# Last mixture of experts: tiles that gather their own rows and put their outputs by token and choice

## The chip, the cores and the metric

The kernel runs on one core of one Trainium2 chip. Its time is the device time of one launch in microseconds, and the figure quoted for it is the median of repeated runs: 1644.35 us over 3 runs (1640.96 to 1646.49) for the kernel before. One further execution was recorded by the profiler. It took 1644.5 us, of which 1642.5 us lie between the first and the last instruction (the span), and every row quoted below comes from it.

## The reference

Two transformer layers over 4 sequences of 512 tokens with 256 channels, in float32: attention, a mixture of 8 experts, a second attention with 16 heads of 16 channels, and a second mixture of 16 experts. Only the last one matters here. Over its input, normalised per token, it computes:

```python
def _L1_ffn_ref(hidden_states, gate_w, w1, w3, w2):
    E, TOP_K = 16, 2
    x = hidden_states.reshape(-1, H)          # 2048 tokens of 256
    probs = jax.nn.softmax(x @ gate_w, axis=-1)
    topk_w, topk_i = jax.lax.top_k(probs, TOP_K)
    topk_w = topk_w / jnp.sum(topk_w, axis=-1, keepdims=True)
    combine = combine.at[jnp.arange(T)[:, None], topk_i].add(topk_w)
    for e in range(E):
        gate_act = jax.nn.silu(x @ w1[e])     # 256 -> 176
        up = x @ w3[e]
        y = gate_act * up @ w2[e]             # 176 -> 256
        out = out + combine[:, e:e + 1] * y
...
x = x + _L1_ffn_ref(_layernorm(x, axis=-1), L1_ffn_gate_w, L1_ffn_w1, L1_ffn_w3, L1_ffn_w2)
```

Each token needs only the two experts that it chose, so the kernel computes 4096 rows (2048 tokens, 2 choices) and not 2048 times 16.

## The kernel before

The program is written by hand, phase after phase. A phase is a block with a short program for each engine, the engines meet at its end, and inside it they are ordered by semaphores alone: there is no scheduler, so what stands in a function is the order on each engine. The activations stay in one tile `x_sb` (`all_x` in the trace), 128 partitions by 16 token tiles by 256.

Products are taken in two parts. `split_matmul` (L46 to L51) multiplies high and low parts of both operands in three passes, so each operand is first split into a rounded copy (ScalarE) and the remainder (VectorE, or GpSimd in other phases).

The part that is changed is the last mixture, and it has four phases:

- `layernorm_phase` (L137), called for the fourth time. Its SyncE program starts the loads of the router and of all expert weights, 8.7 MB (L1584 to L1590). VectorE takes the statistics of the four sequences, ScalarE normalises (`normalize`, L222) into `xn`, TensorE transposes, and ScalarE and VectorE write the two parts of the transposed rows. In this one call `xn` has a place for each of the four sequences (`places = BATCH`, L153). In the other three it has two, and ScalarE then waits for a place's transposes before it writes it again (L224).
- `route1_phase` (L1593). TensorE makes the router logits, ScalarE copies them out, VectorE works out the softmax, the two best experts of each token, and with two sets of counting matmuls the slot of each choice: the choices are sorted by expert, each expert starts at a multiple of 128, and there are 48 tiles of 128 slots, 6144 for 4096 choices. `slot_of` holds the slot of each token and choice, `experts_of` the expert of each tile.
- `experts1_phase` (L1755). ScalarE and VectorE split all weights in 12 pieces (L1892, L1923): 4 of the up weights, 128 by 2816, and 8 of the down weights, by 1024. Meanwhile GpSimd scatters the normalised rows to their slots in the DRAM array `slot_rows` with 32 indirect DMAs (L1809), one for each token tile and choice. TensorE waits for all splits. SyncE waits for all scatters (L1829) and then runs the ring: it loads each tile of 128 slots (L1819) and stores each tile of outputs to `slot_outs` (L1827), four places each. For a tile, TensorE transposes the rows, multiplies up, transposes, multiplies down, and works on neighbouring tiles in one step.
- `combine1_phase` (L1945). GpSimd gathers the outputs back by token with 32 indirect DMAs (L1958), VectorE adds them with their shares (L1969), and SyncE stores each sequence (L1976).

Slots that no choice fills have to hold something finite, so a small phase far ahead of all this, `begin_zero_rows` (L1558), fills `slot_rows` with zeros: a memset on GpSimd and a 6 MB transfer from SyncE, between the first attention and the second layer norm.

## Time and profile before

| | before |
|---|---|
| median of 3 runs | 1644.35 us |
| profiled execution | 1644.5 us |
| its span | 1642.5 us |
| mean granted TensorE clock | 0.927 |
| TensorE busy (matmul), VectorE, ScalarE, GpSimd | 83%, 66%, 54%, 33% |
| layer norm of the last mixture begins | 1362.2 us |
| routing begins | 1383.0 us |
| splitting and scatter begin | 1411.6 us |
| first tile's rows in two parts | 1470.2 us |
| last outputs stored from | 1590.8 us |
| gathers for the sums begin | 1593.7 us |
| last instruction ends | 1642.5 us |

The shares are averages over stages that are bound by different engines, so they say little on the last mixture. The lower part of the table is read instead from the order of time on each engine. Rows are of these kinds: a row of the timeline has the start in us, the duration, the engine, the line, the operation with output and inputs, a count, and in brackets how long the engine had been idle and what ended that. A row of the groups has the busy time, the mean in ns of one, and the idle time ahead. A row of one line has the count, then minimum, median and maximum in ns, and the first and last start. PEclk, or the column behind the busy times in a row of stretches, is the granted clock as a share of 2.4 GHz.

### The profile page before, as it was taken

Reading aid. Unit: us, or ns where it says so; the run is one execution under the profiler, and the core shown is the slowest. Engines: PE = TensorE matmul, PEld = TensorE weight load, DVE = VectorE, ACT = ScalarE, POOL = GpSimd, SP = SyncE. Lnnn points to the kernel's source line nnn. Section 1 sums busy time; section 2 is a strip of 40 time slices with the busy share of each in tenths; the row PEclk is TensorE's granted clock in tenths of the full one; section 3 lists DMA queues with packets and bytes.
Section 4 is the critical chain, followed back from the end, with each engine's and each line's share of the span. In section 5 each row is a group of like instructions: output and inputs, shape, how many; then the busy total and the mean of one; then the engine's idle time right before and its main releaser. Section 6 shows DMA issues by size and latency. Waiting matters only on the chain. (4 is left out here: it accounts for less than half of the span.)

```text
span 1642.5 us, 29847 instructions
## 1 busy us (share of the span) xinstructions
PE 1368.1 (83%) x9203; PEld 1211.1 (74%) x9235; DVE 1078.6 (66%) x2892; ACT 891.9 (54%) x2257; POOL 545.9 (33%) x766
## 2 busy tenths in 40 slices
PE   3899999999999999995899977599999995029970
PEld 3799989898989899984799976377777773018860
DVE  6576767676767777675455564598999984804433
ACT  5455556565656556554344445587777764415530
POOL 4132323132232323220566632344444440550016
PEclk9899999999999999997999997799999996559985
DMA  3000000000000000005100002844445307023324
GB/s 126 19 3 1 21 1 19 0 19 0 19 0 19 0 19 0 1 1 171 36 27 26 0 26 83 174 52 52 51 52 65 37 1 212 29 97 109 105 87 137
DMA packets 75036, 77.77 MB, mean 47 GB/s; under 512 B 6448, under 2 KB 71136, under 8 KB 74976
## 3 DMA queue, kind: packets, MB, share of 16 engines
q1 hardware_dynamic: 71136, 66.52, 17.5%
q0 software_dynamic: 3840, 10.49, 2.2%
q8 instruction: 32, 0.52, 0.1%
q14 instruction: 28, 0.23, 0.0%
HBM read 51.82 MB, written 25.17 MB: 47 GB/s over the span
## 5 line engine op out<-in xcount | busy, mean ns | idle before, releaser
L448 POOL TENSOR_TENSOR l0a_probs<-l0a_probs,a_inverse 128x128 f32<-128x128 f32 x64 | 25.6, 400 | 513.1 <-DVE a_inverse L755 513.1
L657 ACT ACTIVATE l0a_probs<-a_score,a_shift 128x128 f32<-128x128 f32 (+3 forms) x256 | 134.2, 526 | 70.1 <-DVE a_shift L750 64.2
L1397 ACT ACTIVATE a_probs<-a_score,a_shift 128x128 f32<-128x128 f32 (+3 forms) x256 | 134.4, 528 | 53.5 <-DVE a_shift L1466 53.5
L745 DVE CUSTOM_DVE_ANT_0 a_score<-a_score,l0c_causal_row 128x128 f32<-128x128 f32 (+3 forms) x256 | 123.3, 502 | 4.2 <-PE a_score L51 1.6
L1477 DVE TENSOR_TENSOR a_pT_lo<-a_turn,a_pT_hi 128x384 fp32r<-128x384 f32 (+1 forms) x192 | 111.9, 594 | 18.1 <-ACT a_pT_hi L1408 17.7
L763 DVE TENSOR_TENSOR a_pT_lo<-a_turn,a_pT_hi 128x384 fp32r<-128x384 f32 (+1 forms) x192 | 114.9, 599 | 13.5 <-ACT a_pT_hi L667 12.0
L1462 DVE TENSOR_REDUCE a_peak<-a_score 128x1 f32<-128x128 f32 (+3 forms) x256 | 118.7, 484 | 4.3 <-PE a_score L1311 4.3
L667 ACT CAST a_pT_hi<-a_turn 128x384 fp32r<-128x384 f32 (+1 forms) x192 | 97.3, 511 | 42.0 <-PE a_turn L538 41.2
L1296 POOL TENSOR_SCALAR a_probs<-a_probs,a_inverse 128x256 f32<-128x256 f32 (+2 forms) x192 | 109.9, 590 | 0.0
L450 POOL TENSOR_SCALAR l0a_probs<-l0a_probs,a_inverse 128x256 f32<-128x256 f32 (+2 forms) x192 | 109.4, 588 | 0.0
L1319 PE MATMUL a_turn<-all_ident,a_probs 128*128 128x128 f32 x640 | 105.0, 280 | 3.0 <-DVE a_pT_lo L1477 1.8
L538 PE MATMUL a_turn<-l0c_to_order,l0a_probs 128*128 128x128 f32 x640 | 101.9, 274 | 5.9 <-POOL l0a_probs L450 5.9
L911 POOL TENSOR_TENSOR m_hT_lo<-m_square,m_hT_hi 128x512 fp32r<-128x512 f32 x64 | 81.5, 1295 | 74.2 <-ACT m_hT_hi L1007 74.2
L1408 ACT CAST a_pT_hi<-a_turn 128x384 fp32r<-128x384 f32 (+1 forms) x192 | 92.6, 524 | 21.5 <-PE a_turn L1319 21.5
L718 DVE SCALAR_TENSOR_TENSOR a_qT_lo<-a_proj,a_bias_all,a_qT_hi 128x256 fp32r<-128x256 f32 x128 | 56.0, 479 | 60.8 <-ACT a_qT_hi L641 60.8
L49 PE MATMUL a_score<-a_kT_hi,a_qT_hi 128*128 128x128 f32 (+3 forms) x256 | 93.8, 366 | 1.8 <-DVE a_qT_lo L718 1.8
L538 PEld LDWEIGHTS a_turn<-l0c_to_order,l0a_probs 128*128 128x128 f32 x640 | 79.2, 140 | 21.7 <-POOL l0a_probs L450 6.7
L641 ACT ACTIVATE a_qT_hi<-a_proj,a_bias_all 128x256 fp32r<-128x256 f32 x128 | 53.8, 472 | 69.3 <-PE a_proj L51 69.3
L1002 ACT ACTIVATE m_relu<-m_up 128x512 f32<-128x512 f32 x64 | 38.1, 599 | 95.0 <-PE m_up L51 95.0
L49 PE MATMUL a_proj<-a_wv_hi,l_xnT_hi 128*128 128x256 f32 x256 | 78.1, 305 | 7.4 <-DVE a_kT_lo L718 6.8
L49 PE MATMUL a_out<-a_pT_hi,a_v_hi 128*128 128x512 f32 (+3 forms) x256 | 80.3, 314 | 4.3 <-DVE a_pT_lo L763 4.2
L49 PE MATMUL a_out<-a_pT_hi,a_placed_hi 128*128 128x512 f32 (+3 forms) x256 | 83.1, 325 | 0.0
(285 smaller groups left out, 4965.4 us busy)
## 6 DMA issues: line engine op xcount, KB each, us to landing
l_qs<-qk_parts SPq DMA_DIRECT2D x56, 128.0 KB, 4.7
l_ks<-qk_parts SPq DMA_DIRECT2D x56, 128.0 KB, 9.0
slot_rows<-all_zero_row SPq DMA_DIRECT2D x1, 6144.0 KB, 19.5
qk_parts<-p_parts SPq DMA_DIRECT2D x16, 384.0 KB, 2.6
e_rows<-slot_rows SPq DMA_DIRECT2D x48, 128.0 KB, 2.0
slot_outs<-e_outs SPq DMA_DIRECT2D x48, 128.0 KB, 1.7
l1f_w_lo<-in_L_ffn_w_dram SPq DMA_DIRECT2D x4, 1408.0 KB, 11.5
all_x<-in_L_attn_x_dram SPq DMA_DIRECT2D x4, 512.0 KB, 5.6
```

The source lines that it names most:

```text
L49: pe.matmul(out, sh, mh, start=start, stop=False)
L450: last = pool.tensor_scalar(rows, rows, by, 1.0, ALU.mult, ALU.mult)
L538: last = pe.transpose(turn_bank[group % 2][:, col:col + P], probs[u % 2][:, TRI[i] + k * P:TRI[i] + (k + 1) * P], to_order[:, :])
L657: last = act.activation(probs[u % 2][:, TRI[i]:TRI[i] + (i + 1) * P], score_bank[bank][:, col:col + (i + 1) * P], ACT.Exp, bias=shift[:, u ...
L667: act.copy(pT[0][:, at:at + width], turn_bank[group % 2][:, 0:width]).then_inc(turn_high, 1)
L745: last = dve.tensor_tensor_reduce(out=rows, in0=rows, in1=causal_row[:, SEQ - (i + 1) * P:], scale=1.0, scalar=LOWEST, op0=ALU.add, op1=AL ...
L763: dve.tensor_tensor(pT[1][:, at:at + width], turn_bank[group % 2][:, 0:width], f32(pT[0][:, at:at + width]), ALU.subtract).then_inc(turn_r ...
L1296: last = pool.tensor_scalar(rows, rows, by, 1.0, ALU.mult, ALU.mult)
L1319: last = pe.transpose(turn_bank[group][:, col:col + P], probs[v % 4][:, TRI[i] + k * P:TRI[i] + (k + 1) * P], ident[:, :])
L1397: last = act.activation(probs[u % 4][:, TRI[i]:TRI[i] + (i + 1) * P], score_bank[bank][:, col:col + (i + 1) * P], ACT.Exp, bias=shift[:, u ...
L1462: last = dve.reduce_max(peak[:, u % 4, c:c + 1], score_bank[bank][:, col:col + (i + 1) * P], AX.X)
L1477: dve.tensor_tensor(pT[v % 2][1][:, at:at + width], turn_bank[group][:, 0:width], f32(pT[v % 2][0][:, at:at + width]), ALU.subtract).then_ ...
```

## The change

Nothing is scattered ahead of the experts any more. The pieces:

- The layer norm stores its normalised rows to a DRAM array `token_rows` in token order, one 512 KB transfer for each sequence, issued by SyncE behind the weight loads. `xn` has two places now, so ScalarE waits for the transfer of sequence 0 before it writes sequence 2, and for that of sequence 1 before sequence 3.
- The routing inverts the map from choice to slot. For each of the 32 choice tiles it marks in bf16 which row (128) and which tile (48) each choice has, and 32 matmuls sum two codes into a table with a row for each slot: the choice tile, and the row in it. From the table VectorE makes `put_at` (token and choice of each slot, or a place of its own past the real ones where the slot is empty) and `gather_at` (`put_at` modulo 2048, the token).
- The up weights are split inside the routing phase, two of four pieces ahead of the logits' copies and two later, the last of them at the end of VectorE's routing program.
- In the expert phase GpSimd issues everything: a gather of a tile's 128 rows from `token_rows` and a put of a tile's 128 output rows to `choice_outs`, in turn, 48 of each. SyncE has nothing to do there.
- The sums read `choice_outs` with 8 plain transfers of 512 KB from SyncE.
- `begin_zero_rows` is gone.
- Semaphores in the first phase are merged, and the functions take the number of experts and the hidden width from an object, which changes no instruction elsewhere.

The diff, cut to these parts:

```diff
+            if rows_dram is not None:
+                for b in range(BATCH):
+                    sp.wait_ge(xn_ready, batches + b + 1)
+                    sp.dma_start(rows_dram[b * SEQ:(b + 1) * SEQ, :].rearrange("(t p) d -> p t d", p=P),
+                                 xn[:, b % places, :, :]).then_inc(rows_stored[b % places], 16)
+                for i in range(places):
+                    sp.wait_ge(rows_stored[i], 16 * BATCH // places)
...
+                    if rows_dram is not None:
+                        act.wait_ge(rows_stored[b % places], 16 * (b // places))
...
-def begin_zero_rows(nc, zero_row, rows_dram, rows_zeroed):
...
-            pool.memset(zero_row[:, :, :], 0.0).then_inc(zero_ready, 1)
-
-        @block.sync
-        def _(sp):
-            sp.wait_ge(zero_ready, 1)
-            sp.dma_start(rows_dram.rearrange("(s p) d -> p s d", p=P),
-                         zero_row[:, :, :].to_broadcast([P, SLOT_TILES, DM])).then_inc(rows_zeroed, 16)
...
+    def up_pieces(self, high):
+        for e in range(0, self.mix.experts, CUT):
+            yield high[:, e:e + CUT], self.up[:, e:e + CUT]
+
+    def down_pieces(self, high):
+        for e in range(0, self.mix.experts, CUT):
+            for k, rows in enumerate(self.mix.hidden_rows):
+                yield high[rows, e:e + CUT, k], self.down[rows, e:e + CUT, k]
...
+            pe.wait_ge(codes_marked, 1)
+            pe.wait_ge(rows_coded, 1)
+            for c in range(CHOICES):
+                if c % (CHOICES // ROW_CUTS) == 0:
+                    pe.wait_ge(row_marked, c // (CHOICES // ROW_CUTS) + 1)
+                last = pe.matmul(table_bank[:, 0:2 * SLOTS], row_hit[:, c, :], marks[:, c, :, :].rearrange("p a s -> p (a s)"),
+                                 start=c == 0, stop=c == CHOICES - 1)
+            last.then_inc(table_ready, 1)
...
+            act.wait_ge(loads.up_loaded, loads.up_count)
+            high_pieces(pieces[:EARLY])
             for b in range(BATCH):
                 act.wait_ge(logits_made, b + 1)
-                act.copy(logits_T[:, b * SEQ:(b + 1) * SEQ], made_bank[b][0:E1, :]).then_inc(logits_copied, 1)
+                if b >= 2:
+                    act.wait_ge(logits_ready, b - 1)
+                act.copy(logits_T[:, b % 2, :], made_bank[b][0:EX, :]).then_inc(logits_copied, 1)
             act.wait_ge(shifted, 1)
             act.activation(probs[:, :, :], probs[:, :, :], ACT.Exp).then_inc(exp_ready, 1)
+            high_pieces(pieces[EARLY:])
+            act.wait_ge(tile_marked, 1)
+            act.wait_ge(tables_ready, TABLES + 1)
+            act.activation(marks[:, :, 1, :], tile_hit[:, :, :], ACT.Identity, scale=row_code[:, 0:1]).then_inc(rows_coded, 1)
...
-            dve.tensor_copy(slot_of[:, :, :], slot_f[:, :, :])
...
+            mine(dve.tensor_copy(slot_i[:, :], slot_f[:, :]))
+            dve.tensor_scalar(part_i[:, 0, :], slot_i[:, :], 7, None, ALU.logical_shift_right)
+            mine(dve.tensor_scalar(part_i[:, 1, :], slot_i[:, :], P - 1, None, ALU.bitwise_and))
+            mine(dve.tensor_copy(part_f[:, :, :], part_i[:, :, :]))
+
+            dve.tensor_tensor(tile_hit[:, :, :], across(tile_ids[:, :], CHOICES, SLOTS), down(part_f[:, 0, :], CHOICES, SLOTS),
+                              ALU.is_equal).then_inc(tile_marked, 1)
+            dve.wait_ge(tile_marked, 1)
+            dve.tensor_tensor(marks[:, :, 0, :], tile_hit[:, :, :], down(choice_code[:, :], CHOICES, SLOTS), ALU.mult).then_inc(codes_marked, 1)
+            for c in range(0, CHOICES, CHOICES // ROW_CUTS):
+                n = CHOICES // ROW_CUTS
+                dve.tensor_tensor(row_hit[:, c:c + n, :], across(row_ids[:, :], n, P), down(part_f[:, 1, c:c + n], n, P),
+                                  ALU.is_equal).then_inc(row_marked, 1)
...
+            dve.wait_ge(table_ready, 1)
+            mine(dve.tensor_copy(table[:, :, :], table_bank[:, 0:2 * SLOTS].rearrange("p (a s) -> p a s", a=2)))
+            dve.scalar_tensor_tensor(put_f[:, 0, :], table[:, 0, :], float(P), table[:, 1, :], ALU.mult, ALU.add)
+            mine(dve.scalar_tensor_tensor(put_f[:, 1, :], table[:, 0, :], 0.0, own_row[:, :], ALU.is_equal, ALU.mult))
+            mine(dve.scalar_tensor_tensor(to.put_at[:, :], put_f[:, 0, :], float(NOWHERE), put_f[:, 1, :], ALU.add, ALU.add))
+            mine(dve.tensor_scalar(to.gather_at[:, :], to.put_at[:, :], TOKENS - 1, None, ALU.bitwise_and))
+            low_pieces(pieces[EARLY:], EARLY)
...
+            def gather(s):
+                if s >= RING:
+                    pool.wait_ge(x_turned, s - RING + 1)
+                pool.indirect_dma_start(rows[:, s % RING, :], None, rows_dram[:, :],
+                                        bass.IndirectOffsetOnAxis(ap=to.gather_at[:, s:s + 1], axis=0)).then_inc(loaded[s % RING], 16)
+
+            def put(s):
+                pool.wait_ge(out_ready, s + 1)
+                pool.indirect_dma_start(outs_dram[:, :], bass.IndirectOffsetOnAxis(ap=to.put_at[:, s:s + 1], axis=0),
+                                        outs[:, s % RING, :], None).then_inc(stored[s % RING], 16)
+
+            gather(0)
             for i in range(2):
                 pool.memset(h[:, i, :], 0.0).then_inc(padded, 1)
-            pool.wait_ge(rows_zeroed, 16)
-            for t in range(TILES):
-                for j in range(2):
-                    pool.indirect_dma_start(rows_dram[:, :], bass.IndirectOffsetOnAxis(ap=slot_of[:, j, t:t + 1], axis=0),
-                                            xn[:, t, :], None).then_inc(scattered, 16)
-            pool.wait_ge(scattered, 16 * 2 * TILES)
-
-        @block.sync
-        def _(sp):
-            def load(q, r):
-                s = RING1 * q + r
-                if past(s, RING1):
-                    sp.wait_ge(x_turned, s - RING1 + 1)
-                sp.dma_start(rows[:, r % RING1, :], rows_dram[bass.ds(s * P, P), :]).then_inc(loaded[r % RING1], 16)
-
-            def tile_step(q, r):
-                s = RING1 * q + r
-                if exists(s + RING1) and not (isinstance(s, int) and s < 0):
-                    load(q, r + RING1)
-                if exists(s - 2):
-                    sp.wait_ge(out_ready, s - 1)
-                    sp.dma_start(outs_dram[bass.ds((s - 2) * P, P), :], outs[:, (r - 2) % RING1, :]).then_inc(stored[(r - 2) % RING1], 16)
-
-            sp.wait_ge(scattered, 16 * 2 * TILES)
-            for r in range(RING1):
-                load(0, r)
-            run(sp, tile_step)
-            for i in range(RING1):
-                sp.wait_ge(stored[i], 16 * STEPS)
+            for s in range(1, RING):
+                gather(s)
+            for s in range(SLOTS):
+                if s + RING < SLOTS:
+                    gather(s + RING)
+                if s >= 2:
+                    put(s - 2)
+            put(SLOTS - 2)
+            put(SLOTS - 1)
+            for i in range(RING):
+                pool.wait_ge(stored[i], 16 * STEPS)
...
-            pe.wait_ge(w_split, len(list(pieces())))
-            pe.wait_ge(padded, 2)
+            pe.wait_ge(up_split, len(list(loads.up_pieces(up[0]))))
...
+            act.wait_ge(loads.down_loaded, 16 * 2)
+            for high, low in pieces:
+                act.copy(high, f32(low)).then_inc(down_done, 1)
...
-        @block.gpsimd
-        def _(pool):
-            for t in range(TILES):
-                for j in range(2):
-                    pool.indirect_dma_start(picked[:, j, t, :], None, outs_dram[:, :],
-                                            bass.IndirectOffsetOnAxis(ap=slot_of[:, j, t:t + 1], axis=0)).then_inc(gathered[t // BT], 16)
...
-                sp.wait_ge(added, BT * (b + 1))
-                sp.dma_start(out_dram[b].rearrange("(t p) d -> p t d", p=P), x_sb[:, b * BT:(b + 1) * BT, :]).then_inc(stored, 16)
-            sp.wait_ge(stored, 16 * BATCH)
+                for j in range(2):
+                    at = j * TOKENS + b * SEQ
+                    sp.dma_start(picked[:, b, j, :, :], outs_dram[at:at + SEQ, :].rearrange("(t p) d -> p t d", p=P)).then_inc(loaded[b], 16)
+            if out_dram is not None:
+                for b in range(BATCH):
+                    sp.wait_ge(added, BT * (2 * b + 2))
+                    sp.dma_start(out_dram[b].rearrange("(t p) d -> p t d", p=P), x_sb[:, b * BT:(b + 1) * BT, :]).then_inc(stored, 16)
+                sp.wait_ge(stored, 16 * BATCH)
 
...
-            begin_zero_rows(nc, zero_row, rows_dram, rows_zeroed)
```

On SyncE, from the start of the last layer norm, this stood before (`l1f_w_lo` are the raw expert weights, `e_rows` the ring of the expert phase, L142 ends the layer norm):

```order
L1585 DMA l1f_router<-in_L_ffn_gate_w_dram 128x2x16
L1588 DMA l1f_w_lo<-in_L_ffn_w_dram 128x16x176 x4
L1589 DMA l1f_w_lo<-in_L_ffn_w_dram 128x16x256
L1590 DMA l1f_w_lo<-in_L_ffn_w_dram 48x16x256
L142 UNCONDITIONAL_BRANCH
L1813 UNCONDITIONAL_BRANCH
L1819 DMA e_rows<-slot_rows 128x256 x7
```

and this stands there now:

```order
L1584 DMA l1f_router<-in_L_ffn_gate_w_dram 128x2x16
L1588 DMA l1f_up_lo<-in_L_ffn_w_dram 128x16x176 x4
L1592 DMA l1f_down_lo<-in_L_ffn_w_dram 128x16x256
L1592 DMA l1f_down_lo<-in_L_ffn_w_dram 48x16x256
L165 DMA token_rows<-ln_xn 128x4x256 x4
L142 UNCONDITIONAL_BRANCH
L2048 UNCONDITIONAL_BRANCH
L2053 DMA l1mc_picked<-choice_outs 128x4x256 x8
```

Four stores have come in behind the weights, still inside the layer norm, and the ring of the expert phase has gone from this queue.

On GpSimd, from the end of the routing (`l1me_h` is the hidden tile), before:

```order
L1596 UNCONDITIONAL_BRANCH
L1802 UNCONDITIONAL_BRANCH
L1805 MEMSET e_h 128x256 x2
L1809 DMA slot_rows<-l1f_xn,all_slot_of 6144x256 x32
L1758 UNCONDITIONAL_BRANCH
L1954 UNCONDITIONAL_BRANCH
L1958 DMA c_picked<-slot_outs,all_slot_of 128x256 x32
```

and now:

```order
L1889 UNCONDITIONAL_BRANCH
L1894 DMA l1me_rows<-token_rows,l1f_gather_at 128x256
L1904 MEMSET l1me_h 128x256 x2
L1894 DMA l1me_rows<-token_rows,l1f_gather_at 128x256 x6
L1899 DMA choice_outs<-l1me_outs,l1f_put_at 10368x256
L1894 DMA l1me_rows<-token_rows,l1f_gather_at 128x256
L1899 DMA choice_outs<-l1me_outs,l1f_put_at 10368x256
```

The two blocks of 32 indirect DMAs have become one alternation of 96 beside the matmuls.

On VectorE, at the end of the routing (`l1mr_` are tiles of the routing phase), before:

```order
L1740 CAST all_slot_of<-r_slot_f 128x32
L1742 TENSOR_TENSOR r_ended<-r_tile_ids,r_tiles_to 128x768
L1744 TENSOR_REDUCE r_expert_f<-r_ended 128x48
L1745 TENSOR_SCALAR r_expert_f<-r_expert_f 128x48
L1749 COPY r_packed<-r_expert_f 128x12
L1751 SCALAR_TENSOR_TENSOR r_packed<-r_expert_f,r_packed 128x12 x5
L1752 CAST all_experts_of<-r_packed 128x12
```

and now, where the rows from L1827 to L1837 are the six that stood there before:

```order
L1818 TENSOR_TENSOR l1mr_tile_hit<-l1mr_tile_ids,l1mr_part_f 128x1536
L1821 TENSOR_TENSOR l1mr_marks<-l1mr_tile_hit,l1mr_choice_code 128x32x48
L1824 TENSOR_TENSOR l1mr_row_hit<-l1mr_row_ids,l1mr_part_f 128x1024 x4
L1827 TENSOR_TENSOR l1mr_ended<-l1mr_tile_ids,l1mr_tiles_to 128x768
...
L1837 CAST l1f_experts_of<-l1mr_packed 128x12
L1840 COPY l1mr_table<-l1mr_table_bank 128x96
L1841 SCALAR_TENSOR_TENSOR l1mr_put_f<-l1mr_table 128x48
L1842 SCALAR_TENSOR_TENSOR l1mr_put_f<-l1mr_table,l1mr_own_row 128x48
L1843 SCALAR_TENSOR_TENSOR l1f_put_at<-l1mr_put_f 128x48
L1844 TENSOR_SCALAR l1f_gather_at<-l1f_put_at 128x48
L1764 TENSOR_TENSOR l1f_up_lo<-l1f_up_lo,l1w_up_hi 128x2816 x2
```

Six wide instructions have come in ahead of the tile experts, five narrow ones and two pieces of the weights behind them.

## Rows read from the trace of the kernel before

**Rows 1.** The page, its first line.

```profile
span 1642.5 us, 29847 instructions
```

**Rows 2.** Groups by line and shape, 1411 to 1470 us, the splitting pieces.

```profile
L1923 DVE TENSOR_TENSOR l1f_w_lo<-l1f_w_lo,l1f_w_hi 128x2816 fp32r<-128x2816 f32 x4 | 12.1, 3087 | 2.8 <-ACT l1f_w_hi L1892 2.8
L1892 ACT CAST l1f_w_hi<-l1f_w_lo 128x2816 fp32r<-128x2816 f32 x4 | 9.9, 2534 | 17.8 <-PEq L1596 17.8
L1923 DVE TENSOR_TENSOR l1f_w_lo<-l1f_w_lo,l1f_w_hi 128x1024 fp32r<-128x1024 f32 x4 | 4.8, 1209 | 0.0
...
L1892 ACT CAST l1f_w_hi<-l1f_w_lo 128x1024 fp32r<-128x1024 f32 x4 | 4.2, 1039 | 0.0
```

**Rows 3.** One line, the scatters of the expert phase.

```profile
L1809 POOL DMA_INDIRECT slot_rows<-l1f_xn,all_slot_of x32: 956/960/5366, 1412.5 to 1464.5; - x32
```

**Rows 4.** The order of time on VectorE, head of the expert phase.

```profile
1414.23 21.17 DVE L1923 TENSOR_TENSOR l1f_w_lo<-l1f_w_lo,l1f_w_hi 128x2816 fp32r<-128x2816 f32 x12 [2.85 <-ACT l1f_w_hi L1892]
1470.16 0.42 DVE L1930 TENSOR_TENSOR e_xT_lo<-e_x,e_xT_hi 128x256 fp32r<-128x256 f32 x1 [34.76 <-ACT e_xT_hi L1900]
```

**Rows 5.** Stretches: length, busy us of PE, PEld, DVE, ACT, POOL, PEclk, DMA share, GB/s.

```profile
1500.00:1540.00 40.00, 40.00 (x263) 35.34 (x261) 18.28 (x49) 20.67 (x64) 0.00 (x0) 1.00 0.33 105
```

**Rows 6.** One line, the stores of output tiles.

```profile
L1827 SPq DMA_DIRECT2D slot_outs<-e_outs x48: 332/350/366, 1477.4 to 1590.8; - x48
```

**Rows 7.** One line, the gathers for the sums.

```profile
L1958 POOL DMA_INDIRECT c_picked<-slot_outs,all_slot_of x32: 942/946/1124, 1593.7 to 1633.1; - x32
```

**Rows 8.** The order of time on VectorE, the last sums.

```profile
1635.84 3.38 DVE L1969 SCALAR_TENSOR_TENSOR all_x<-c_picked,all_share,all_x 128x256 f32<-128x256 f32 x8 [6.86 <-DMA c_picked<-slot_outs,all_slot_of]
```

**Rows 9.** The order of time on GpSimd, then VectorE, around the zero rows.

```profile
755.69 0.31 POOL L1567 MEMSET all_zero_row<- 128x256 f32 x1 [11.11 <-POOLq L366]
...
756.87 1.41 DVE L176 BATCH_NORM_STATS2 ln_stats<-all_x 128x6 f32<-128x256 f32 x4 [1.46 <-PEq L1560]
```

**Rows 10.** The order of time on SyncE, the last weight load.

```profile
1378.33 4.22 SPq L1590 DMA_DIRECT2D l1f_w_lo<-in_L_ffn_w_dram  x1
```

**Rows 11.** DMA issues: tiles, queue, count, KB each, median us to landing.

```profile
out_dram<-all_x SPq DMA_DIRECT2D x4, 512.0 KB, 3.2
...
l1f_w_lo<-in_L_ffn_w_dram SPq DMA_DIRECT2D x1, 768.0 KB, 15.5
slot_rows<-l1f_xn,all_slot_of POOLq DMA_INDIRECT x32, 2.4
...
l0a_bias_rows<-in_L_attn_bq_dram SPq DMA_DIRECT2D x1, 8.0 KB, 4.9
```

**Rows 12.** The order of time on ScalarE, sequence 2 is normalised.

```profile
1370.40 2.07 ACT L228 ACTIVATE l1f_xn<-all_x,ln_offset,ln_rstd 128x256 f32<-128x256 f32 x4
```

**Rows 13.** The order of time on VectorE, end of the layer norm and the routing.

```profile
1380.58 0.69 DVE L199 TENSOR_TENSOR l1f_xnT_lo<-ln_turned,l1f_xnT_hi 128x512 fp32r<-128x512 f32 x1 [0.16 <-ACT l1f_xnT_hi L235]
1383.05 0.10 DVE L1695 MEMSET r_expert_f<- 128x54 f32 x1 [1.78 <-PEq L142]
...
1392.53 0.42 DVE L1703 TENSOR_REDUCE r_stat<-r_logit 128x16 f32<-128x256 f32 x1 [8.22 <-PE r_logit L1654]
...
1403.46 0.42 DVE L1728 TENSOR_TENSOR r_square<-r_count,r_full 128x256 f32<-128x256 f32 x1 [2.58 <-PE r_count L1664]
...
1407.77 0.95 DVE L1742 TENSOR_TENSOR r_ended<-r_tile_ids,r_tiles_to 128x768 f32<-128x768 f32 x1
...
1411.21 0.17 DVE L1752 CAST all_experts_of<-r_packed 128x12 int32<-128x12 f32 x1
```

**Rows 14.** The order of time on GpSimd, two scatters beside the weight splits.

```profile
1427.47 5.37 POOL L1809 DMA_INDIRECT slot_rows<-l1f_xn,all_slot_of  x1 [0.30 <-issue]
1433.14 1.97 POOL L1809 DMA_INDIRECT slot_rows<-l1f_xn,all_slot_of  x1 [0.30 <-issue]
```

**Rows 15.** One line, the first loads of x, and their landing.

```profile
L92 SPq DMA_DIRECT2D all_x<-in_L_attn_x_dram x4: 442/496/507, 0.8 to 2.4; - x4
...
DMA to landing us min/median/max: 3.4/5.6/7.4
```

373 lines of the change are left out of this document (203 added, 170 removed).

## The prediction

> **What bounds the kernel now.** I read the page's first line, for the span of 1642.5 us [rows 1], then the chain of waits, then the order of time on each engine over the last 280 us, phase by phase. The reader should see that no engine bounds the last mixture as a whole. Its four phases have four limits.
>
> In the sums, GpSimd is the limit. It issues 32 gathers from 1593.7 to 1633.1 [rows 7], 1.27 us each, and VectorE's last eight sums come behind them at 1635.84 for 3.38 us [rows 8]. In the head of the expert phase it is GpSimd again. Its 32 scatters start from 1412.5 to 1464.5 [rows 3]. The first remainder of a tile's rows starts at 1470.16, and VectorE had ended the weight splits 34.76 us before [rows 4]. In the tile loop it is TensorE, busy for 40.00 of 40.00 us at the full clock [rows 5], at (1590.8 - 1477.4) / 47 = 2.41 us a tile [rows 6]. In the routing it is VectorE's chain, 1383.05 to 1411.38 [rows 13]. The layer norm ends where SyncE has issued its last weight load, 1378.33 + 4.22 = 1382.55, 1.3 us after VectorE's last instruction [rows 10, 13].
>
> **The zero rows go.** Their memset starts at 755.69 and the layer norm at 756.87 [rows 9]. Without the phase the norm takes the memset's place: -1.1 us, bounds 0 and -1.2. The 6 MB transfer lay beside work without transfers and gives nothing more.
>
> **The layer norm waits for its own stores.** The stores of rows stand on SyncE behind the weights, so the first is issued no sooner than 1382.55. The last weight load, issued at 1378.33, lands 15.5 us later, at 1393.8 [rows 10, 11]. An 8 KB bias issued behind other loads took 4.9 us to land, where 512 KB with nothing ahead took 3.2 [rows 11]: a transfer on this queue stands in line. The four first loads of x give the cost of one 512 KB transfer in line: the first lands at 0.8 + 3.4, the last at 2.4 + 7.4, so (9.8 - 4.2) / 3 = 1.9 us [rows 15]. Hence store 0 lands at 1393.8 + 1.9 = 1395.7. ScalarE's normalising of sequence 2, which began at 1370.40 [rows 12], waits for it. From there to the end of VectorE's last remainder, 1380.58 + 0.69, were 10.9 us [rows 12, 13]. Store 1 lands at 1397.6, before sequence 3 needs it, and the last stores land beside the transposes. So the phase ends at 1406.6 in place of 1382.55: +24.1. Lower bound: the stores overtake the weights, the first lands at 1382.55 + 3.2 = 1385.8, and the phase costs +14.1. Upper bound: the first takes a whole 3.2 us behind the weights, +25.4. I take 24.1, since the bias row is nearest to a small transfer behind big ones.
>
> The Trainium skill, "DMA: Bandwidth & Descriptors", section "Queues, rings and completion order", says that each DMA engine takes descriptors in ring order and that a semaphore's increment lands only after every earlier write of that engine. By that rule the cost is the upper case, about 24; with overtaking it would be 14.
>
> **The routing grows.** Wide VectorE instructions cost 0.95 us at 768 columns [rows 13], 1.21 at 1024 and 3.09 at 2816 [rows 2], so 1.05 ns a column and 1.75 us at 1536.
> - ScalarE splits two up pieces, 2 x 2.53 us [rows 2], ahead of the logits' copies. They end 5.3 us into the phase, while TensorE makes logits for most of the 9.5 us up to VectorE's first read (1392.53 [rows 13]), so they are hidden. But the third and fourth copy now also wait until TensorE has transposed the first two, which it does only after all logits. That puts about two short copies behind its last matmul: +1.0, bounds 0 and +5.1 (both pieces bare).
> - Four small ones move behind the hits and into VectorE's 2.58 us wait for the counts [rows 13]: -0.5.
> - Slot to row and tile, four narrow ones for one: +0.7.
> - Tile marks and codes, 2 x 1.75: +3.5. Row marks, 4 x 1.21: +4.8. ScalarE's codes (about 1.4 us) and the 32 matmuls lie beside these and beside the 3.6 us from the tile ends to the tile experts (1407.77 to 1411.38 [rows 13]).
> - Table to addresses, five narrow ones: +1.1.
> - Two up pieces at the end of the program, with nothing beside them: 2 x 3.09 = +6.2.
>
> Sum +16.8. Lower bound +12, if writing bf16 halves half of the wide ones. Upper bound +21.
>
> **The head of the expert phase shrinks.** It was 1470.16 - 1411.38 = 58.8 us. Now: 0.3 for the change of phase, 1.04 for ScalarE's first down piece, then VectorE's eight, 8 x 1.21 [rows 2], less 0.2 of overlap: 10.8. That is -48.0. The first gather (about 1 us to issue, 2.4 to land [rows 11]) lies beside it. What is late next is the second gather. While VectorE split pieces of 1024 columns, two scatters took 5.37 and 1.97 us, one after the other [rows 14]. At that pace gather 1 is issued some 7.5 us in and lands in time for tile 1. If it is held until the splits end, tile 1 comes 4 us late: that is the upper bound, and 0 my value.
>
> The Trainium skill, "SBUF — State Buffer", section "Who interferes with whom", says that a VectorE instruction with two SBUF inputs shuts out a GpSimd instruction that reads SBUF, and that one with a single SBUF input does not. The two rows agree on the first half. On the second, the loop's VectorE instructions each read one operand from PSUM, so by the rule GpSimd is undisturbed in the loop.
>
> **The loop gets a second pacemaker.** GpSimd issues a gather and a put for each tile: 2 x 1.27 = 2.54 us [rows 7] against TensorE's 2.41. Behind a put that waits for the outputs stands the next gather. Over 44 steps that have both, GpSimd falls back 44 x 0.13 = 5.7 us. A gather is asked for four tiles ahead, 9.6 us, of which issue and landing take 3.4 (0.96 [rows 3] and 2.4), so 6 us of lag stops nothing. In the last four steps only puts are left and most of the lag is made up. I take +1.5, bounds 0 and +15 (rival 2). A last put that is issued slowly and lands in 2.4 adds +1.0 to the end of the phase.
>
> **The sums.** They took 1642.5 - 1593.7 = 48.8 us. Eight loads of 512 KB land 3.4 + 7 x 1.9 = 16.7 us after the first issue [rows 15]. VectorE's sums of the first three sequences lie beside them. The last sequence's take 3.4 [rows 8], and its store 3.2 to land [rows 11]: 23.4 with a tenth for the wait. -25.4, bounds -22 (loads a fourth slower) and -27 (VectorE sets the pace).
>
> **Sum.** -1.1 + 24.1 + 16.8 - 48.0 + 1.5 + 1.0 - 25.4 = -31.1 us. The profiled execution took 1644.5, within 0.2 of the median of the runs. Forecast: **1613 us**.
>
> **The rivals.**
> 1. *The stores are not held by the weights.* They write to DRAM while the weights read it, and each engine may have room. The layer norm then costs 10 less: 1603. Against it speaks the bias row. Chance 0.15.
> 2. *GpSimd sets the pace of the loop, a little.* Each of the 96 waits on a semaphore, which the gathers of before did not. At 2.9 us a pair the lag is 44 x 0.49 = 21.6 us; less the 6 of room, +15 in place of +1.5: 1627. For it: 2.54 is already above 2.41. Chance 0.15.
> 3. *GpSimd's descriptors are slowed by VectorE inside the loop, and the kernel is slower.* The scatters of before, part of them beside VectorE's splits, averaged (1464.5 - 1412.5) / 31 = 1.68 us [rows 3]. Two of those make 3.36 a tile: 44 x 0.95 - 6 = +36, and the forecast turns to 1648. That is about the point from which it decides: at 3.6 a pair, 1658, slower than before; with two like those of rows 14 in each tile, 7.3 us, far slower. The place is GpSimd's line of gathers and puts, with TensorE waiting for rows. Against it: beside the sums, which also ran on VectorE, the gathers stayed at 946 ns in the median and 1124 at most [rows 7]. By the skill's rule above it does not happen either, and the time stays 1613. Chance 0.10.
>
> My forecast has 0.60. The likeliest case alone runs from 1606 to 1621. The range is 1600 to 1630: it takes in rivals 1 and 2 and leaves out rival 3 and both outer corners. What can be told from no change is some 0.3% (4.9 us). Faster: 0.60 + 0.15 + 0.15 less 0.02 for corners = 0.88. Within: 0.03. Slower: 0.09.
>
> **What the changed profile would show.** ScalarE idle for some 25 us in the last layer norm, ended by the DMA of `token_rows`: if the idle is near 15, step two is wrong. The routing near 45 us. From its end to the first tile's remainder 11 us. In the loop TensorE is busy nearly throughout and GpSimd too. If TensorE's transposes of rows wait for the gathers, rival 2 or 3 is at work, and the mean of a GpSimd DMA tells which. The last phase lasts near 23 us with DMAs as what VectorE waits for. A loop pitch above 2.8 us would make the forecast wrong.

## The result, and the profile after

| | before | after |
|---|---|---|
| median | 1644.96 us (4 runs, 1640.96 to 1646.49) | 1618.43 us (4 runs, 1617.06 to 1620.58) |
| span of the profiled execution | 1642.5 us | 1616.5 us |

The ratio is 0.9844, with a 95% interval of 0.9823 to 0.9864. The forecast was 1613 with a range of 1600 to 1630. The time lies inside, but 5 us above the forecast, and one step of the sum, the sixth row below, was short by more than that.

The stages, from the first instruction of each in the order of time:

| stage | before | after | change | predicted |
|---|---|---|---|---|
| up to the last layer norm | 1362.2 | 1360.9 | -1.3 | -1.1 |
| layer norm | 20.8 | 44.5 | +23.7 | +24.1 |
| routing | 28.7 | 44.7 | +16.0 | +16.8 |
| head, to the first remainder of rows | 58.5 | 10.2 | -48.3 | -48.0 |
| tile loop, to the last output's issue | 120.6 | 123.5 | +2.9 | +1.5 |
| last output's issue to the sums' first transfer | 2.9 | 10.8 | **+7.9** | **+1.0** |
| sums | 48.8 | 21.9 | -26.9 | -25.4 |
| sum | | | -26.0 | -31.1 |

The rows of after that answer to those of before, in the order of the stages. First VectorE where the zero rows were, the row that answers to [rows 9]:

```profile
756.73 0.43 DVE L180 BATCH_NORM_STATS2 ln_stats<-all_x 128x6 f32<-128x256 f32 x1 [0.33 <-PEq L372]
```

VectorE stands idle there for 0.33 us, where it stood for 1.46. That is the 1.1 us of this step. The -1.3 in the table is not its measure, since in the kernel after and its variants the last layer norm begins anywhere from 1358.0 to 1364.9 us for the same work.

Next the order of time (start in us, duration, engine, line, operation, count, and the idle time ahead with what ended it) on ScalarE and SyncE in the layer norm, with the transfer's group (KB each, median us from issue to landing):

```profile
1394.21 2.07 ACT L234 ACTIVATE ln_xn<-all_x,ln_offset,ln_rstd 128x256 f32<-128x256 f32 x4 [25.02 <-DMA token_rows<-ln_xn]
...
1372.31 8.40 SPq L1592 DMA_DIRECT2D l1f_down_lo<-in_L_ffn_w_dram  x2
1380.76 20.09 SPq L165 DMA_DIRECT2D token_rows<-ln_xn  x4
...
token_rows<-ln_xn SPq DMA_DIRECT2D x4, 512.0 KB, 7.4
```

ScalarE's idle time ahead of the third sequence, nothing worth naming in [rows 12], is now 25.02 us and ends with the landing of a store. SyncE comes to its first store at 1380.76, behind the last weight load.

Then VectorE in the routing and in the head of the expert phase, to be held against [rows 13, 4]:

```profile
1415.73 0.42 DVE L1776 TENSOR_REDUCE l1mr_stat<-l1mr_logit_bank 128x16 f32<-128x256 f32 x1 [1.50 <-PE l1mr_logit_bank L1697]
...
1426.12 0.42 DVE L1801 TENSOR_TENSOR l1mr_square<-l1mr_count_bank,l1mr_full 128x256 f32<-128x256 f32 x1 [1.90 <-PE l1mr_count_bank L1708]
...
1431.08 1.76 DVE L1818 TENSOR_TENSOR l1mr_tile_hit<-l1mr_tile_ids,l1mr_part_f 128x1536 bf16<-128x1536 f32 x1
1432.87 1.76 DVE L1821 TENSOR_TENSOR l1mr_marks<-l1mr_tile_hit,l1mr_choice_code 128x1536 bf16<-128x1536 bf16 x1
1434.55 4.62 DVE L1824 TENSOR_TENSOR l1mr_row_hit<-l1mr_row_ids,l1mr_part_f 128x1024 bf16<-128x1024 f32 x4
...
1443.72 6.09 DVE L1764 TENSOR_TENSOR l1f_up_lo<-l1f_up_lo,l1w_up_hi 128x2816 fp32r<-128x2816 f32 x2
1451.19 9.16 DVE L2005 TENSOR_TENSOR l1f_down_lo<-l1f_down_lo,l1w_down_hi 128x1024 fp32r<-128x1024 f32 x8 [1.37 <-ACT l1w_down_hi L1974]
1460.28 0.74 DVE L2012 TENSOR_TENSOR l1me_xT_lo<-l1me_x,l1me_xT_hi 128x256 fp32r<-128x256 f32 x2
```

The added wide instructions cost what their columns said, and the first remainder of rows follows the splits at once. In [rows 4] it came 34.76 us behind them.

The loop is read by GpSimd's first put and by the pitch of one VectorE instruction a tile. That line is shown in two stretches (count, then ns minimum, median, maximum, first and last start):

```profile
1468.45 1.01 POOL L1899 DMA_INDIRECT choice_outs<-l1me_outs,l1f_put_at  x1 [3.72 <-ACT l1me_outs L1997]
...
L2012 DVE TENSOR_TENSOR l1me_xT_lo<-l1me_x,l1me_xT_hi x24: 414/425/426, 1463.9 to 1520.1; 128x256 fp32r<-128x256 f32 x24
...
L2012 DVE TENSOR_TENSOR l1me_xT_lo<-l1me_x,l1me_xT_hi x22: 424/425/427, 1522.6 to 1576.5; 128x256 fp32r<-128x256 f32 x22
```

The first 24 come every (1520.1 - 1463.9) / 23 = 2.44 us, the last 22 every (1576.5 - 1522.6) / 21 = 2.57 us. So the loop runs at one pace for its first half and at another for its second. The first put waited 3.72 us for the outputs of tile 0, and the gather for tile 7, which stands behind it, is issued at 1469.76, 6.2 us ahead of that tile's remainder.

Last the end of the expert phase. The order of time on GpSimd, one line of the phase's end (L1853, the drain of GpSimd's queue), the chain of waits at the start of the sums (start, us, what), and VectorE's sums:

```profile
1583.76 0.97 POOL L1899 DMA_INDIRECT choice_outs<-l1me_outs,l1f_put_at  x1 [0.30 <-ACT l1me_outs L1997]
...
L1853 POOLq DRAIN  x1: 7903/7903/7903, 1586.5 to 1586.5; - x1
...
1594.60 0.36 SPq L2053
...
1595.01 4.89 DMA l1mc_picked<-choice_outs
...
1599.93 13.25 DVE L2045 SCALAR_TENSOR_TENSOR all_x<-l1mc_picked,l1f_share,all_x 128x256 f32<-128x256 f32 x32 [18.18 <-DMA l1mc_picked<-choice_outs]
```

The last put is issued at 1583.76 and has landed when the drain starts at 1586.5. The drain lasts 7.90 us, and the sums' first transfer is issued 0.2 us after it has ended. VectorE then adds 32 times without a stop, where it waited for gathers before [rows 7, 8]. In the kernel before, GpSimd had the expert phase's drain early, beside the first steps of the tile loop, and SyncE's plain stores [rows 6] ended the phase:

```profile
L1758 POOLq DRAIN  x1: 2677/2677/2677, 1467.1 to 1467.1; - x1
```

### The profile page after: what moved, and what is told of

The parts are those of the page before. It is cut to its first block and busy times, and to the rows that moved or that the text cites. A ratio compares the mean times of both kernels' runs of the same rounds, so it can differ in the third digit from the quotient of the medians.

```text
span 1616.5 us, 29673 instructions
## 1 busy us (share of the span) xinstructions
PE 1373.0 (85%) x9235; PEld 1214.9 (75%) x9267; DVE 1088.5 (67%) x2906; ACT 893.3 (55%) x2258; POOL 570.9 (35%) x801
## 5 line engine op out<-in xcount | busy, mean ns | idle before, releaser
L263 PE MATMUL ln_turned<-all_ident,ln_xn 128*128 128x128 f32 x128 | 30.3, 414 | 70.1 <-DVE l1f_xnT_lo L203 28.7
```

## The experiments

The theories after the result were three. The tail is GpSimd's drain, and the drain is priced by the number of indirect transfers since the last one: 2.68 us after 32, 7.90 us after 96, both 0.082 to 0.084 us each. The loop's second half is paced by GpSimd's pair of gather and put. The layer norm's 24 us are landings that stand in line on SyncE's queue. All changes below are made to the changed kernel. The profiled executions of these variants begin the last layer norm at 1358 to 1365 us although the work ahead of it is the same, so verdicts rest on the lengths of stages first and on medians second.

**The sums moved into the expert phase's block.**

```diff
+        spare = f32(loads.up[:, :, :, :]).rearrange("p e k n -> p (e k n)")[:, 0:2 * TILES * DM]
...
+        @block.sync                       # in experts_phase
+        def _(sp):
+            for i in range(RING):
+                sp.wait_ge(stored[i], 16 * STEPS)
+            ...                           # the loads, and VectorE's sums, of combine_phase
...
-            combine_phase(nc, mix, x_sb, to, outs_dram, out)
```

> The sums are moved into the block of the expert phase: SyncE waits there for the last puts and then loads the sixteen half megabytes of chosen rows (into the memory of the up weights, which are used up by then), VectorE adds and SyncE stores, all with the same instructions as before; only the end of a phase between the last put and the sums is gone. Theory D (the 10.8 us from the last put's issue to the sums' first load are 2.4 us of landing and then GpSimd's drain of 7.9 us at the phase end, for which every engine waits): the stretch falls to about 3 us, the drain still stands in the trace but beside the sums, and the time falls by 7.5 to 8.5 us, to about 1610.5. Rival B (the stretch is the landing of the last puts and the starting of the next phase's loads; the drain is only a record of that wait): the time stays within 2 us of 1618.4.

Measured: 1611.51 us over 5 runs, ratio to before 0.9802 (0.9789 to 0.9816). Last put, drain, and the first loads of the sums:

```profile
1584.32 0.97 POOL L1903 DMA_INDIRECT choice_outs<-l1me_outs,l1f_put_at  x1 [0.30 <-ACT l1me_outs L2001]
...
L1853 POOLq DRAIN  x1: 7903/7903/7903, 1587.0 to 1587.0; - x1
...
1586.83 7.20 SPq L2046 DMA_DIRECT2D l1f_up_lo<-choice_outs  x8
```

The same drain of 7903 ns is there, beside the loads. The tail is 1586.83 - 1584.32 = 2.5 us and not 10.8. The span lost 7.7 us, the median 6.9. That is what theory D gives: the issue and landing of a put are 2.5 us of the tail, and the wait for the drain is the rest. This run takes the whole phase end away, so it doesn't tell the drain from the rest of a phase end. The next two runs keep the phase end and change the drain in it.

**The outputs stored by slot.**

```diff
-                if s >= 2:
-                    put(s - 2)
+        @block.sync
+        def _(sp):
+            ...
+                    sp.dma_start(outs_dram[bass.ds((s - 2) * P, P), :], outs[:, (r - 2) % RING, :])
```

> The outputs are no longer put by token and choice but stored by slot by SyncE, one plain 128 KB transfer each, so that GpSimd issues 48 indirect transfers (the gathers) in this phase and not 96; the sums read the same addresses and so do the same work on rows in another order. Theory D1 (GpSimd's drain at the phase end costs a fixed price for each indirect transfer since the last one: 2.68 us after 32 in the kernel before, 7.90 us after 96): the drain takes 48 x 0.083 = 4.0 us and the tail is 4 us shorter, 0.8 us of it lost again to the slower landing of a plain store (3.2 against 2.4 us). Rival D2 (a fixed price of a phase end after puts, or a wait for the landings): the drain stays at 7.9 us. On the loop: if the put and gather pair of 2.57 us sets its pace of 2.453 us, the loop gets faster, by up to the 2.9 us that it lost against before; if TensorE does, it stays within 0.5 us. Time by D1 with an undisturbed loop: about 1615.

This kernel leaves out the way back from slots to tokens: its sums add rows in slot order, so its output is not the reference's. It serves for its times only.

Measured: 1607.34 us over 4 runs, ratio 0.9780 (0.9762 to 0.9799). The drain, the last gather, and the loop's pitch in two stretches:

```profile
L1853 POOLq DRAIN  x1: 5163/5163/5163, 1564.2 to 1564.2; - x1
...
1564.45 0.94 POOL L1894 DMA_INDIRECT l1me_rows<-token_rows,l1f_gather_at  x1 [1.51 <-PE l1me_x L1943]
...
L2018 DVE TENSOR_TENSOR l1me_xT_lo<-l1me_x,l1me_xT_hi x24: 415/425/425, 1464.1 to 1520.5; 128x256 fp32r<-128x256 f32 x24
...
L2018 DVE TENSOR_TENSOR l1me_xT_lo<-l1me_x,l1me_xT_hi x22: 423/425/425, 1522.9 to 1574.4; 128x256 fp32r<-128x256 f32 x22
...
1583.53 7.11 SPq L2059 DMA_DIRECT2D l1mc_picked<-choice_outs  x8
```

The drain's record begins before the last gather does. It ends at 1569.4, which is 4.0 us after that gather's end at 1565.4: 48 x 0.083, as D1 had it. The saving is larger than D1's 4 us, because I had overlooked that GpSimd without puts is through 14 us before the sums' first transfer at 1583.53, so the whole drain is covered. The last output is issued at 1581.34, so the tail is 2.2 us with the phase end still in place: the rest of the 10.8 was the drain. Rival D2 falls. On the loop: the pitch is 2.45 us in both halves, GpSimd waits 1.51 us for TensorE ahead of each gather, and from the first remainder to the last the loop takes 114.0 us in place of 116.2. The pair of gather and put is what slows the second half, by 2.2 us. The median is 4.2 us under that with the sums moved, 2.2 of it from here.

**One more drain in the middle of the loop.**

```diff
                 if s >= 2:
                     put(s - 2)
+                if s == 20:
+                    pool.drain()
```

> GpSimd gets one more drain of its own in the middle of the expert phase, after the put of tile 18: 25 gathers and 19 puts have been issued by then, 52 indirect transfers follow. Theory D1 (a drain costs 0.083 us for each indirect transfer since the last drain): the one in the middle takes 44 x 0.083 = 3.6 us and the one at the phase end 52 x 0.083 = 4.3 us, not 7.9. Rival D3 (the price goes by the transfers since the program's start, or by the phase, whatever has been drained): the one at the end stays at 7.9 us. The time says little here, since GpSimd, which has no slack in the second half of the loop, is held up in the middle by what it saves at the end: within 4 us of 1618.4.

Measured: 1621.5 us, in a single run. The drain at the end, the one in the middle, and GpSimd around it:

```profile
L1853 POOLq DRAIN  x1: 4301/4301/4301, 1592.4 to 1592.4; - x1
...
L1913 POOLq DRAIN  x1: 6943/6943/6943, 1511.5 to 1511.5; - x1
...
1513.79 0.99 POOL L1899 DMA_INDIRECT choice_outs<-l1me_outs,l1f_put_at  x1 [0.30 <-issue]
1519.15 0.97 POOL L1894 DMA_INDIRECT l1me_rows<-token_rows,l1f_gather_at  x1 [4.37 <-issue]
```

The drain at the end is 4.30 us, 52 x 0.083, as D1 had it. The middle one reads 6.94 and not 3.6, but its record starts at 1511.5, while a gather and a put still run. From that put's end (1513.79 + 0.99) to the drain's end (1518.44) are 3.66 us, 44 x 0.083. So a drain's record is read by its end and by the last instruction ahead of it. Rival D3 falls: what has been drained is not paid again. The tail was 3.6 us shorter and the loop longer by 7.1, about twice what the drain took, which leads to the last section.

**The stores of rows on ScalarE's own queue.**

```diff
-                    sp.wait_ge(xn_ready, batches + b + 1)
-                    sp.dma_start(rows_dram[...], xn[:, b % places, :, :]).then_inc(rows_stored[b % places], 16)
...
+                    act.wait_ge(xn_ready, batches + b + 1)      # in normalize(b), behind its last instruction
+                    act.dma_start(rows_dram[...], xn[:, b % places, :, :]).then_inc(rows_stored[b % places], 16)
```

> The four stores of the normalised rows are issued by ScalarE on its own queue, each right after the rows are written, and no longer by SyncE behind the ten weight transfers. Theory Q (the layer norm waits because the stores stand in line behind the weights on SyncE's queue): the first store lands 3 to 8 us after its issue and not 33 us after the phase's start; the layer norm falls from 44.5 us to 24 to 32, and the routing grows by 0 to 8 us, since its first copies then wait for the up weights, which share the transfer engines; time lower by 8 to 17 us, 1602 to 1610. Rival S (the sixteen transfer engines are simply full with weights, and a store on any queue gets its share only): the layer norm stays above 40 us and the time within 3 us of 1618.4.

Measured: 1603.08 us over 4 runs, ratio 0.9751 (0.9730 to 0.9771). ScalarE, and the stores' group:

```profile
1368.65 0.40 ACTq L235 DMA_DIRECT2D token_rows<-ln_xn  x1
...
1375.24 2.07 ACT L230 ACTIVATE ln_xn<-all_x,ln_offset,ln_rstd 128x256 f32<-128x256 f32 x4 [3.33 <-DMA token_rows<-ln_xn]
...
1389.60 0.22 ACT L1723 CAST l1mr_router_hi<-l1f_router 128x32 fp32r<-128x32 f32 x1 [3.08 <-PEq L142]
...
token_rows<-ln_xn ACTq DMA_DIRECT2D x4, 512.0 KB, 6.8
```

The layer norm is 27.1 us and not 44.5, the routing 44.2, half a us less where 0 to 8 us more were expected. A store lands 6.8 us after its issue although the weights flow all the while, where one with nothing beside it took 3.2 [rows 11]. It is slowed beside them and doesn't wait for them. So 17.4 of the 24 us are a place in line on one queue. What is left are ScalarE's 3.33 us for a place and 3.08 at the phase end for the last landing.

**The stores ahead of the down weights, on SyncE's queue.**

```diff
-                                    loads=lambda sp: loads.start(sp, gate_w, (w1, w3), w2))
+                                    loads=lambda sp: loads.start(sp, gate_w, (w1, w3)),
+                                    late_loads=lambda sp: loads.start_down(sp, w2))      # behind the stores
```

> All on SyncE's queue again, in another order: router and up weights, the four row stores, and the down weights behind them. Theory Q (the stores stand in line behind what was issued before them on their queue): the first store lands when the up weights have, some 20 to 23 us after the phase's start, and the others follow within 2 to 4 us of their issue; the layer norm takes 29 to 34 us, with the routing unchanged (the down weights have 50 us left), and the time falls by 10 to 15 us, to 1603 to 1608. Rival S (the engines are full as long as weights flow, and the order on the queue is nothing): the layer norm stays at 40 us or more.

Measured: 1612.00 us over 4 runs, ratio 0.9794 (0.9773 to 0.9814). ScalarE's wait for a store, in the list of waits (total us, times, longest):

```profile
ACT ln_xn L235 <- DMA token_rows<-ln_xn: 13.3, 1, 13.3
```

The layer norm is 32.8 us. The wait is 13.3 us with four weight transfers of 1.4 MB ahead of the stores, 25.0 with the two down transfers ahead as well, 3.3 with none. It grows with what stands ahead, so the line is shown from both sides. The stage moved as expected (29 to 34), while the median of 1612.0 missed the 1603 to 1608. The stages leave part of that open: layer norm 11.7 shorter, routing 0.7 longer, and the loop up to the last put 5.0 us longer than in the changed kernel (128.5 for 123.5), which the last section takes up.

**A place for each sequence.**

```diff
-        places = 2
+        places = BATCH if rows_dram is not None else 2
```

> The normalised rows get a place for each of the four sequences, so that ScalarE waits for no store in the layer norm; the phase still ends only when all four stores have landed. Theory Q with the line on the queue: the stores are all issued by 1385 but land behind the weights, at about 1398 to 1401; the layer norm falls from 44.5 to 38 to 41 us and no further, the time by 3 to 6 us, to about 1614. Rival A (the whole loss is ScalarE's wait for a free place): the layer norm falls back to 21 to 26 us and the time by 18 to 23 us.

Measured: 1612.13 us over 4 runs, ratio 0.9809 (0.9791 to 0.9826). The waits of the layer norm, and the stores' line with what follows it, us from issue to landing (minimum, median, maximum):

```profile
ACT l1mr_router_hi L1723 <- PEq L142: 19.2, 1, 19.2
...
L165 SPq DMA_DIRECT2D token_rows<-ln_xn x4: 1462/2048/3542, 1378.1 to 1383.7; - x4
...
DMA to landing us min/median/max: 11.3/11.6/13.0
```

ScalarE waits for no place any more, and then waits 19.2 us at the phase's end. The stage is 37.5 us, 7 less, just below the 38 to 41 expected. Rival A falls: two waits stood one behind the other for the same landings, and taking away the first alone hands most of it to the second.

**No wait for a store at all.** The rows lie in memory that ScalarE writes only later.

```diff
+                    late_half = f32(up[0][:, E1 // 2:, :, :]).rearrange("p e k n -> p (e k n)")[:, 0:TILES * DM]
...
-                for i in range(places):
-                    sp.wait_ge(rows_stored[i], 16 * BATCH // places)
...
+            act.wait_ge(rows_stored, 16 * BATCH)      # in the routing, ahead of the late up pieces
```

> The stores go by ScalarE's own queue as in the run with that change alone, and the normalised rows of the four sequences lie in the later half of the up weights' high parts, which ScalarE writes only some 30 us later: nothing in the layer norm waits for a store. Theory W (the layer norm's 24 us over its 20.7 are nothing but waits for landings): it takes 21.5 to 23.5 us. The up weights then become the next limit: the routing's first copies wait for them until some 27 us after the layer norm's start, so the routing grows by 3 to 6 us over 44.5, and the time is 1598 to 1603. Rival: the layer norm has a second cost of 3 us or more in the stores' issue on ScalarE (4 x 0.4 us is seen) or in the shared engines, and nothing is gained on the 1603.1 of the own queue alone.

Measured: 1604.65 us over 4 runs, ratio 0.9744 (0.9726 to 0.9761). ScalarE's last part in the layer norm with the routing's first instruction, and SyncE:

```profile
1381.87 0.59 ACT L235 CAST l1f_xnT_hi<-ln_turned 128x512 fp32r<-128x512 f32 x1 [0.27 <-PE ln_turned L257]
1387.29 0.22 ACT L1717 CAST l1mr_router_hi<-l1f_router 128x32 fp32r<-128x32 f32 x1 [4.84 <-PEq L142]
...
1376.20 10.68 SPq L1586 DMA_DIRECT2D l1f_down_lo<-in_L_ffn_w_dram  x2
```

Nothing is gained on the own queue alone (the routing took 45.4 for its 44.2, the loop 1.8 us more), and theory W missed: the layer norm is 25.4 us, though all engines' work in it ended at 1382.5. SyncE was held until 1386.9 by the issue of the down weights, and the phase end waited for it. This is a third wait on the same transfers, which neither the prediction nor the expectation had. It is the rival's case, a second cost in the shared engines: with the stores beside them the weights were issued until 25.0 us after the layer norm's start, where it was 20.3 in the kernel before ([rows 10]: 1382.55, less 1362.2).

**All of these waits off, with the sums moved.** First the two good changes together, as a base:

> Two changes together that were run apart: the sums in the expert phase's block (no phase end between the last put and them) and the row stores on ScalarE's own queue. They lie in different stages, so the savings should add up: by the spans of the two runs, tail 8.3 us shorter and layer norm 17.4 us shorter than the changed kernel's, 25.7 us together, so 1592.7; if the two share a cause or the drop in the granted clock seen at the loop's end with the own queue (2.6 us) comes again, 1593 to 1596. Not additive would be above 1598.

Measured: 1595.20 us over 5 runs, ratio 0.9701 (0.9688 to 0.9714). Layer norm 27.1, routing 44.2, tail 2.5: the two savings add up. Then this on top:

```diff
+        @block.sync                       # in route_phase
+        def _(sp):
+            loads.start_down(sp, down)
...
             for b in range(BATCH):
+                if b == 2:
+                    act.wait_ge(loads.up_loaded, loads.up_count)
+                    high_pieces(pieces[:EARLY])
```

> As the last, and the normalised rows lie in the later half of the up weights' high parts (no wait for a place), the down weights are issued by SyncE in the routing's block, and the logits of two sequences are copied ahead of the first up pieces. Theory I (in the run without store waits the layer norm still ended 4.8 us late because SyncE was held up issuing the down weights, and the phase end waits for it): the layer norm takes 21 to 22.5 us. The up weights then land 2 to 4 us into the routing, which takes 45 to 48.5 us. Time: 1588 to 1592. Rival U (with the up weights as the limit, what the layer norm loses the routing gains one for one): layer norm and routing together stay at 70 to 71 us, and the time at that of the two changes alone.

Measured: 1591.40 us over 5 runs, ratio 0.9681 (0.9668 to 0.9695), the fastest version of all. ScalarE at the change of phase:

```profile
1380.56 0.59 ACT L235 CAST l1f_xnT_hi<-ln_turned 128x512 fp32r<-128x512 f32 x1 [0.27 <-PE ln_turned L257]
1382.17 0.22 ACT L1722 CAST l1mr_router_hi<-l1f_router 128x32 fp32r<-128x32 f32 x1 [1.02 <-PEq L142]
...
1387.85 0.58 ACT L1735 COPY l1mr_logits_T<-l1mr_made 16x512 f32<-16x512 f32 x1 [1.75 <-PE l1mr_made L51]
1388.33 4.97 ACT L1726 CAST l1w_up_hi<-l1f_up_lo 128x2816 fp32r<-128x2816 f32 x2
```

The layer norm is 21.6 us, so theory I holds for that stage. But the routing took 49.2, over the 45 to 48.5 expected, and the two together 70.8, against 71.2 for the base. That is rival U's sum, but its cause holds for a part only. The last up weights are issued at 1368.5 and land 17.3 us later, at 1385.8, 3.6 us into the routing. The up pieces begin only at 1388.33, right behind the second logits' copy, which waited for TensorE. So of the 6.0 us by which they begin later in this stage than in the base, 3.6 are the weights and some 2.5 are the copies that this version put ahead of them. What the pieces would give if they began with the landing was not run. Of the 3.8 us between the medians the layer norm and the routing explain 0.5, and the sums take 0.4 of it back. The profiled executions differ by 3.6 us ahead of the last layer norm, in code that both share word for word. What that is stays open, so that the time lay inside theory I's 1588 to 1592 is luck.

**The late up pieces on GpSimd.**

```diff
+            for n, (high, low) in enumerate(pieces[EARLY:]):
+                pool.wait_ge(up_done, EARLY + n + 1)
+                pool.tensor_tensor(low, f32(low), f32(high), ALU.subtract).then_inc(up_split, 1)
...
-            low_pieces(pieces[EARLY:], EARLY)
```

> The two late pieces of the up weights' low parts (128 x 2816 elements each, 6.1 us on VectorE at the end of the routing) are made by GpSimd, which is idle there, beside VectorE's work on the tables. Theory G (they are done by GpSimd within the 25 us that VectorE still works on slots and tables): the routing falls from 44.7 to 38.5 to 39.5 us and the time by about 6 us, to 1612.5. Rival C (GpSimd takes over 12 us for one, or the two engines shut each other out of the memory since both read two inputs from it): VectorE's own instructions in the routing get longer or TensorE's loop waits for the last piece, and less than 3 us are gained or some lost.

Measured: 1623.37 us over 4 runs, ratio 0.9857 (0.9839 to 0.9876), so nothing is gained on the changed kernel's 0.9844. Whether the whole time is longer can't be told, since the intervals overlap, but the stage is. GpSimd, then VectorE:

```profile
1424.08 12.20 POOL L1687 TENSOR_TENSOR l1f_up_lo<-l1f_up_lo,l1w_up_hi 128x2816 fp32r<-128x2816 f32 x2 [13.33 <-ACT l1w_up_hi L1730]
...
1426.60 3.64 DVE L1792 CAST l1mr_top_id<-l1mr_top_at 128x32 f32<-128x32 uint32 x1
1430.28 6.61 DVE L1795 TENSOR_TENSOR l1mr_hit<-l1mr_ids,l1mr_top_id 128x256 f32<-128x256 f32 x2
```

GpSimd needs 6.1 us for a piece, twice VectorE's time, and that would have fitted. But a cast of 32 columns, 0.18 us otherwise, ends with GpSimd's first piece at 1430.2, and of the next pair, 0.76 us otherwise, the first takes 6.28 us and ends 0.3 us past GpSimd's second piece (1436.3). VectorE loses 3.5 + 5.9 us and the routing grows by 3.9 in place of shrinking by 6. Rival C holds. The Trainium skill, "SBUF — State Buffer", section "Who interferes with whom", says that whoever is first gets the shared pair of ports for its whole instruction and that a cast can be among those shut out. The trace agrees: the cast was held for 3.5 us and the instruction behind it for 5.9, each to the end of a GpSimd instruction of 6.1.

## Why the prediction was right or wrong

- **The zero rows**: right where it can be read, 1.46 - 0.33 = 1.1 us less idle time on VectorE. The table's -1.3 agrees by luck, since the spread of that row is larger.
- **The layer norm waits for its own stores**: right in mechanism and size. Store 0 was put at 1395.7, 1.3 less for the earlier start, and ScalarE went on at 1394.2. Two small errors cancel in that. The last weights landed 16.0 us after their issue and not 15.5, and a store in line cost less than the 1.9 us taken from the loads of x: store 0 landed 1.1 us behind the weights (1394.1 behind 1393.0) and store 1 1.3 us behind it. The bias row was also weaker evidence than the step took it for: it landed at 11.3 us, 0.7 ahead of the 256 KB load that had been issued just before it. The own queue (3.3 us of wait), the other order (13.3) and the four places (19.2 at the end) show the line on the queue. Rival 1, that stores don't wait for weights, is true of another queue only. What the step didn't see is that the same landings are waited for twice.
- **The routing**: right. The third and fourth copy cost 10.3 - 9.5 = 0.8 for 1.0. The marks took 1.76 each and the row marks 4.62. Writing bf16 halved nothing, so the lower bound had nothing behind it.
- **The head**: right, 10.2 us for 10.8. Gathers 1 to 3 took 2.83, 1.93 and 1.97 us beside VectorE's splits but were in time.
- **The loop**: mechanism named, size short, +2.9 for +1.5. GpSimd does fall back, but the room was not the 6 us that the step worked out. At the measured pitch it was used up after 24 tiles, 24 x (2.57 - 2.44) = 3 us. The step named the reason without pricing it: a gather stands behind a put that waits for outputs, so the one for tile 7 was issued 6.2 us ahead of its use and not 9.6, and landed 3.4 ahead. With the slot stores it was issued 10.0 us ahead. From then on GpSimd paced the loop, as in rival 2, at 2.57 a tile and not at 2.9. Slot stores took 2.2 us of it back. Rival 3 did not come: an issue beside the loop's VectorE work stayed at 0.97 to 0.99 us.
- **"A last put that is issued slowly and lands in 2.4 adds +1.0 to the end of the phase"**: the term that was mis-sized, +7.9 measured. Landing and slow issue were right (2.5 us). Left out was that the last phase with indirect transfers ends only when GpSimd has drained, at 0.083 us for each of 96. The drain of 32 was in the trace of before, at no cost because it lay beside the loop; the step moved the last indirect transfer to the phase's end and took that cover away. That the number still fell into the range is owed to its width and to the 3.2 us below, not to this step.
- **The sums**: right, with VectorE as the pace, the better of the two bounds given.

The tail's 6.9 us and the loop's 1.4 above the forecast, less 3.2 in which the other terms came out better, make the 5.1 us between the forecast's -31.1 and the -26.0 of the spans.

## What to carry to other kernels

Where work moves to GpSimd's indirect transfers, count them up to the next phase end and look at what then covers GpSimd's drain, since all engines wait for it. Before taking a wait away, list everything else that waits for the same transfers: here it was a place, the phase end, SyncE's own issue and the splitting of the up weights, one behind the other. Stores that something waits for belong on a queue of their own and not behind megabytes of loads.
